# Two chained attention layers: table conversions on GpSimd, reciprocals widened earlier in a step, sums turned a step later

**Trace summary.** The page is one execution under the profiler, slowest core; times in us unless marked ns, Lnnn a source line. Parts: engine busy times, 40 slices in busy tenths (PEclk is TensorE's granted clock), DMA queues, the critical chain, the costliest instruction groups (busy, mean ns, idle before and its releaser), DMA issues.

```text
span 1023.8 us, 18630 instructions; the slowest of 8 cores (1002.0 to 1023.8 us)
## 1 busy us (share of the span) xinstructions
PE 943.9 (92%) x7007; PEld 307.7 (30%) x7007; DVE 783.8 (77%) x2014; ACT 623.5 (61%) x823; POOL 295.4 (29%) x330
## 2 busy tenths in 40 slices
PE   1899999999999999999989999989999999999997
PEld 0232223322232222223333334432333222322322
DVE  3967888888788888788875467877788898788653
ACT  1066777787777778678765565125545455466675
POOL 5101116283453636447311102035421001011100
PEclk9668999999899899899997689999999999999998
DMA  5000025410000100011015013223544555552570
GB/s 139 0 1 1 2 43 93 106 28 20 11 21 11 31 17 15 18 29 36 12 36 130 1 29 85 70 56 86 123 118 107 122 151 118 117 118 67 130 166 8
DMA packets 26865, 63.24 MB, mean 62 GB/s; under 512 B 10104, under 2 KB 10448, under 8 KB 26616
## 3 DMA queue, kind: packets, MB, share of 16 engines
q1 hardware_dynamic: 19448, 54.11, 22.7%
q0 software_dynamic: 7328, 7.94, 3.3%
HBM read 60.13 MB, written 1.87 MB: 61 GB/s over the span
## 4 chain that ended last, share of the span: by engine, by line
PE 76%; DVE 16%; ACT 3%; issue 3%; DMA 1%; POOL 0%; SPq 0%; ACTq 0%; DVEq 0%; POOLq 0%
PE P L1069 21%; PE P L976 13%; PE P L1046 7%; DVE maxes L1491 7%; PE P L1093 6%; PE P L988 6%; PE P L1024 4%; DVE junk L1514 3%; PE P L1153 3%; PE P L1062 2%; PE P L995 2%; ACT probs L1327 2%; PE P L1029 2%; PE P L1130 1%; PE P L1173 1%
## 5 line engine op out<-in xcount | busy, mean ns | idle before, releaser
L1327 ACT ACTIVATE probs<-P 128x896 f32<-128x896 f32 (+1 forms) x560 | 479.1, 878 | 222.5 <-PE P L1046 129.8
L1491 DVE TENSOR_REDUCE maxes<-P 128x1 f32<-128x392 f32 (+1 forms) x800 | 403.2, 557 | 86.4 <-PE P L976 84.7
L1069 PE MATMUL P<-probs,vals 128*17 128x224 f32 (+2 forms) x2912 | 292.0, 475 | 0.2 <-ACT probs L1327 0.2
L1514 DVE CUSTOM_DVE_ANT_1 junk<-P,mstage 112x392 bf16<-112x392 f32 x448 | 232.2, 563 | 60.2 <-PE P L988 54.4
L976 PE MATMUL P<-keys,q_stack 24*128 24x392 f16 (+1 forms) x800 | 192.4, 363 | 21.0 <-DVE maxes L1491 11.7
L976 PEld LDWEIGHTS P<-keys,q_stack 24*128 24x128 f16 (+1 forms) x800 | 55.4, 92 | 260.6 <-DVE maxes L1491 140.2
L1029 PE MATMUL P<-q_two,keys 25*128 25x448 f16 x672 | 132.7, 386 | 0.0
L825 POOL TENSOR_SCALAR high<-projected,marks 128x448 f16<-128x448 f32 (+1 forms) x33 | 45.5, 1378 | 241.3 <-ACT projected L1336 240.8
L988 PE MATMUL P<-keys,q_stack 48*112 48x392 f16 x448 | 95.1, 375 | 12.6 <-DVE maxes L1514 9.0
L1046 PE MATMUL P<-bstage,flip 112*56 112x448 f16 (+1 forms) x616 | 94.5, 390 | 0.0
L1336 ACT ACTIVATE projected<-P,biases 128x448 f32<-128x448 f32 (+2 forms) x72 | 44.7, 623 | 54.3 <-PE P L1093 52.8
(11 more groups left out here) (155 smaller groups left out, 827.2 us busy)
## 6 DMA issues: line engine op xcount, KB each, us to landing
mstage<-t_bf SPq DMA_DIRECT2D x64, 343.0 KB
bstage<-t_hi SPq DMA_DIRECT2D x12, 514.5 KB
bstage<-t_lo SPq DMA_DIRECT2D x12, 514.5 KB
mstage<-t_back SPq DMA_DIRECT2D x8, 686.0 KB
lone<-t_lone SPq DMA_DIRECT2D x16, 257.2 KB
rwide<-d_rden POOLq DMA_DIRECT2D x11, 224.0 KB, 5.0
sums<-d_rden POOLq DMA_DIRECT2D x11, 224.0 KB, 5.0
wg<-in_wg POOLq DMA_DIRECT2D x6, 386.0 KB, 5.1
```

The lines of the kernel that those rows point to most:

```text
L1069: last = mm(P[32 * h:32 * h + HD + 1, PV, own], table[:, kt, h, :], probs[:, REAL[s] % 3, h, own], start=kt == 0 and part == 0, stop=kt == ...
L1327: A(probs[:, n % 3, 2 * p:2 * p + 2, 0:w], P[:, bank:bank + 2, 0:w], ACT.Exp).then_inc(exp_done, 1)
L1491: V.tensor_reduce(out=maxes0[0:size, unit.i % 2, t, HALVES[r], c:c + 1], in_=P[0:size, bank_of(job), 0:HALF], op=ALU.max, axis=AX.X).then_ ...
L1514: V.tensor_tensor_reduce(out=junk[:, PLAN.nth[job] % 3, 0:KC].rearrange("q (n a) -> q n a", n=W), in0=P[0:QT, bank_of(job), 0:KC].rearrang ...
```

**Old kernel.**

| | before |
|---|---|
| time, three runs | 1013.03, 1017.58 (median), 1025.65 us |
| profiled execution: its time / its span on the slowest core | 1025.55 / 1023.8 us |
| span of the eight cores | 1002.0 to 1023.8 us |
| TensorE (PE) busy | 943.9 us, 92% |
| VectorE (DVE) busy | 783.8 us, 77% |
| ScalarE (ACT) busy | 623.5 us, 61% |
| GpSimd (POOL) busy | 295.4 us, 29% |
| chain that ended last | PE 76%, DVE 16%, ACT 3% |

**Computes.**

```python
# layer 0: queries at 56x56, keys and values of the 3x3 stride-2 pooled image (28x28 = 784 keys)
attn = softmax(einsum('bnd,bdk->bnk', q, k2) / temperature)      # 8 heads x 2 mixture parts
attn = (attn * pi.reshape(-1, 1, 1)).reshape(B * N_HEAD, m, N, N2).sum(1)
out = einsum('bnk,bvk->bnv', attn, vt)                           # then 1x1 conv, batch norm, + x
# layer 1: layer norm over channels, 8 heads, all 3136 keys
h = leaky(einsum('ijc,dc->ijd', rel, w0) + b0)                   # bias network on relative positions
h = leaky(einsum('ijc,dc->ijd', h, w1) + b1)
bias = einsum('ijc,hc->ijh', h, w2) + b2
attn = stable_softmax(einsum('bhdi,bhdj->bhij', q, k) * scale + bias)
out = einsum('bhij,bhdj->bhdi', attn, v)                         # then 1x1 conv, + residual
```

**Patch.** The conversion of a finished network round into its three tables moves from VectorE to GpSimd; the 21 network jobs are laid over 24 steps. On ScalarE an "e" job (the widening) comes right after the sums' copy, between a step's two exponentials, instead of behind both. The sums of direct units are turned one step later (but for the last unit), and unit 22 goes by way of DRAM. Steps with eight first passes give two to the next step, the odd bands' multiplication (and with it their output job) comes three steps earlier, the query projections of bands 0, 2 and 4 a step later, and the bridge has 16 steps instead of 17.

```diff
-DIRECT, STAGGER = 22, 4
+DIRECT, STAGGER = 23, 4
-BRIDGE = 17
+BRIDGE = 16
...
     if i >= DIRECT:
-        at["turned"] = max(at["copied"], before.get("spread", 0))
+        at["turned"] = max(at["copied"] + (i < FIRST1 - 1), before.get("spread", 0))
...
-    follow("multiplied", at["widened"] + gap)
+    follow("multiplied", at["widened"] + gap - (3 if gap == 7 and UNITS[i].u % 2 else 0))
...
+        self.singles = {s: [("c", g, r) for g in self.pairs[s, "a"] if not g[0].biased for r in range(4)] for s in range(-PRE, LAST)}
+        for s in range(-PRE, END0):
+            if len(self.singles[s]) == 8:
+                self.singles[s + 1] += self.singles[s][6:]
+                self.singles[s] = self.singles[s][:6]
...
-            at = self.start(i - 1) - (4 if unit.biased else 6 + AHEAD) + (i == 0)
+            at = self.start(i - 1) - (4 if unit.biased else 6 + AHEAD) + (i == 0 or (i < FIRST1 and unit.i > 0 and unit.u in (0, 2, 4)))
...
         for n in range(len(NET)):
-            put(n, "b", "n", n)
+            put(n + n // 6, "b", "n", n)
...
-        singles = [("c", g, r) for g in groups if not g[0].biased for r in range(4)]
+        singles = self.singles.get(s, [])
... # GpSimd
+            def network(job):
+                n = job[1]
+                r, depth = NET[n]
+                if depth < 2:
+                    return
+                pool.wait_ge(net_act, n + 1)
+                made = back(r)[:, ::-1, :]
+                hi, bf, lo = (tab[:, r * TC:(r + 1) * TC].rearrange("p (x y) -> p x y", y=SPAN) for tab in (tab_hi, tab_bf, tab_lo))
+                G.tensor_copy(hi, made).then_inc(table_made, 1)
+                G.tensor_copy(bf, made).then_inc(table_made, 1)
+                pool.wait_ge(table_made, 3 * r + 1)
+                G.tensor_tensor(lo, made, hi, ALU.subtract).then_inc(table_made, 1)
...
+                        elif job[0] == "n":
+                            network(job)
... # ScalarE
-                        elif what[0] == "j":
+                        elif what[0] == "j" and not (sums_from and what[1][0] == "e"):
                             serve(what[1])
                         if what == sums_from:
                             take_sums(s)
+                            for job in PLAN.jobs[s, "b"]:
+                                if job[0] == "e":
+                                    serve(job)
... # VectorE: network(job) returns at depth 2; the two copies and the subtraction are gone
```

More of the change, by code:

```diff
@@ L1639, in network @@
                 r, depth = NET[n]
+                if depth == 2:
+                    return
                 dve.wait_ge(net_act, n + 1)
[L1641 to L1652, removed]
+                if r:
+                    dve.wait_ge(net_mm, NET.index((r - 1, depth + 1)) + 1)
+                V.scalar_tensor_tensor(out=lots[:, 3 + depth, 0:TC], in0=lots[:, depth, 0:TC], scalar=0.1,
+                                       in1=lots[:, depth, 0:TC], op0=ALU.mult, op1=ALU.max).then_inc(net_dve, 1)
             own, partner = slice(B_LOG, B_LOG + 4), slice(B_LOG + 4, B_LOG + 8)
```

**Forecast.** TensorE was taken to set the pace in the unbiased attention layer (first 500 us), VectorE close behind. The sum was 1017.6 - 5 - 5 - 2 - 1 = about 1005 us, 1.2% faster, with 8 times in 10 between 993 and 1017.

**After the run.** Faster: a run takes 2.6% less time than it did.

The changed kernel takes 996.59 us (median of six runs, 990.68 to 1002.01), against 1025.4 us for six runs of the kernel before (1013.03 to 1028.4; the three known at first had a median of 1017.58). The ratio is 0.9742, with a 95% interval of 0.9705 to 0.978: faster by 2.6%, some 26 us. The ratio is taken over the executions in the fast state alone, so it stands for some 26 us where the medians of all six lie 28.8 us apart. The profiled execution took 990.68 us, with a span of 988.9 us on its slowest core and 980.2 to 988.9 us over the eight.

The account below looks back on a forecast made before the run.

Parts of the forecast that it names:

- The likeliest class: Whole kernel: time within 2% of before, chance 0.83; faster by over 2% had 0.14, slower by over 2% 0.03.
- Converting the tables on GpSimd: Bias network stretch: about half of VectorE's 9.7 us of table conversions won, 5 us; nothing gained where VectorE has room.
- Widening earlier and turning later: Between 400 and 640 us: takes most of TensorE's 7.6 us of waits; 5 us, since the second exponential is pushed back.
- Unit 22 by way of DRAM: Direct path: taking one unit out saves its wait and eight small matmuls, some 2 us by estimate.
- The placement of projections, outputs and first passes: Splitting the four steps with eight score passes, and shifting projections: worth about 1 us.
- the way to the other side: Last units and bridge: later turning delays layer norm, TensorE idles at low clock, gains are eaten, leaving 1024 us.
- the later layer norm: Last units: later turning of the sums delays their layer norm, part of the case leaving 1024 us.
- the idle bridge at a low clock: Shortened bridge: TensorE idles and its granted clock stays low, part of the case leaving 1024 us.
- the bridge has one step fewer: Bridge: the same work in one step fewer, worth nothing.

**Why the prediction was right in direction and half too small.**

The time, 996.59 us, lay in the stated range of 993 to 1017, below the 1005 given as likeliest. The likeliest class, within 2%, was wrong: the kernel became 2.6% faster (ratio 0.9742, 0.9705 to 0.978), more than twice the 1.2% forecast.

**The main cause is the part on the sums of the last unbiased units, and within it the place of the widening.** This part widens a unit's reciprocals on ScalarE between a step's two exponentials, turns the sums a step later, and sends unit 22 by way of DRAM. Put alone into the kernel before, with the bridge of 16 steps, it brings 1.55% (ratio 0.9845) of the 2.6%; put back alone in the changed kernel, it costs 1.2% (0.9858 for 0.9742). Put back one at a time, this part, the tables and the placement of jobs cost 1.2, 0.7 and 0.3%, 2.1 of the 2.6 together. ScalarE copies the shifted queries of each unit of layer 0 once, which marks the units in the traces; unit 28 is the first of layer 1. From unit 21's copy to unit 28's, layer 0's last group and the bridge, a core that took 214.4 us takes 200.5; with the part alone in the kernel before, the eight cores take 201.0 to 206.4. With nothing but the widening back behind both exponentials, the same stretch takes 207.8 to 212.3 us on the eight cores, for 199 to 202 in the changed kernel, and the kernel 1007.68 us (0.9835, 0.9744 to 0.9926, which overlaps the interval of the change).

**Converting the tables on GpSimd was predicted at 5 us: the mechanism held, and the size came near.** The sum took half of the conversions' 9.7 us, as nothing is gained where VectorE has room. Before, TensorE and VectorE took turns on the chain that ended last there, and the conversions were 7.9% of it. With the conversions back on VectorE the kernel takes 1004.18 us, 0.7% more, or 7 us (0.9812 for 0.9742; the intervals overlap, the traces of the stretch do not: 101.8 to 107.3 us on the eight cores, against 91.5 to 94.0 with GpSimd). The stretch of the network (units 0 to 4) went from 99.8 us to 93.8 on one core of each kernel, and is 92.9 with the 21 network jobs back in 21 steps.

**Widening earlier and turning later was predicted at 5 us, and unit 22 at 2 more: this is the step that failed.** The sum counted TensorE's own waits for widened reciprocals and copied sums (7.6 us) as the most that could be had, and took off a part for the later second exponential. Between units 21 and 28 the change brought 13.9 us, and the part alone 13.4 on five of the eight cores. The waits did shrink as forecast: between 400 and 640 us from 5.5 to 1.3 us for the widening, from 2.1 to 0.4 us for the copied sums, and all of TensorE's idle time in the stretch fell by 8.0 us, from 16.2 to 8.2. What was left out, but for unit 22's 2 us, is its busy time, which fell by 5.8 us: 3.5 of them between units 24 and 25, from where work went away (16 spreading matmuls lay there before, none after, as unit 22 needs none and unit 23's come later), and 1.9 in the bridge, where the granted clock rose from 0.92 to 1.00.

What a late widening costs beyond the wait is seen with the widening alone put back. In one step compared in both forms, TensorE ran nothing for 1.51 us and VectorE, whose multiplication reads what TensorE spreads, for 2.17; with the early one it was 0.70 and 1.16. From unit 25 to unit 28 a core took 142.2 us for 133.6, and of these 8.6 us only 2.5 are idle time of TensorE. For the rest it was busy longer, at a granted clock of 0.88, 0.89 and 0.98 in the three stretches, against 0.93, 1.00 and 1.00 with the early one. Where the stretch from unit 25 to 26 kept the full clock on one core in the late form, it took 25.6 us, and 27.8 where part of it was at half; the early form takes 23.9 at full clock. So the late form costs 1.7 us there at full clock, and the lower clock 2.2 more.

That the wait brings the lower clock about is not shown: on the core that kept the full clock the wait was 1.51 us as well, and in the kernel before, which widens late too, the clock was 0.94 and 1.00 between units 25, 26 and 27 on six of eight cores, and 0.78 and 0.76 on the slowest. The Trainium skill, "TensorE: Matmul & The Clock Gate", section "Part 1: The HAM clock gate (the "warmup" mystery)", says that activity releases a clock of 1.2 GHz to 2.4 GHz. The traces agree on the two levels: the granted clock in them is half or full, 0.50 for the 6.8 us that began 0.8 us after the wait of 1.51 us, say, and 1.00 for the 99 us before. They differ on activity: on one core of the changed kernel the clock was half for 23.9 us in which TensorE was busy throughout.

**Unit 22 by way of DRAM was predicted at 2 us: the kernel's time shows nothing of it.** With that unit alone put back on the direct path the kernel took 994.55 us (0.9704, 0.9627 to 0.9782), no slower than with it by DRAM. The 3.1 us that its turn and spread cost between units 24 and 25 (22.0 for 18.9) come back in part in the bridge (79.2 for 80.9): going by DRAM delays layer norm of the second band, and the key projections with it, into the bridge. Cores that kept the full clock from unit 21 to 28 took 201.7 us with the unit direct and 198.9 with it by DRAM, so some 2.8 us are there to be had; but only one core of the changed kernel kept it, and the medians of the eight are 202.1 and 200.6.

**The placement of projections, outputs and first passes was predicted at 1 us.** With it put back the kernel takes 998.49 us, 0.27% more (0.9769 for 0.9742, intervals overlapping). It is not without effect on TensorE's order: a step without a job feeds its values matmul in two halves round the score passes, and 101 steps do so for 84. Units 7 to 14 and 14 to 21, taken together, were 241.7 us before and 240.3 after on one core of each kernel, the latter at a lower clock (0.97 and 0.94 against 0.99 and 0.97). At the full clock the new order took 115.9 and 116.9 us for the two, in the run with the widening alone back; on the slowest core of the changed kernel, at 0.90 and 0.89, it took 124.9 and 127.0. What the order gave, the clock took back.

**Of the way to the other side, the later layer norm came and the idle bridge at a low clock did not.** The later layer norm shows in the 1.8 us that the bridge is shorter with unit 22 direct. The bridge got shorter all the same, from 84.6 to 80.9 us on the cores compared, as its clock rose from 0.92 to 1.00; on other cores of the changed kernel it took up to 84.0 us, at 0.96. That the bridge has one step fewer was put at nothing, and gave next to nothing: with 16 steps and the part on the sums put back it took 84.3 us.

One guess about the level failed too, and it brought the time into the range by luck: 1017.6 us was the median of three runs, and six have 1025.4. The same gains and the same range counted from there would have given some 1012 us and a lower end of 1001, above the 996.59 measured.

What stays open: turning the sums a step later was not tried by itself. Late widening brings the stretch to about 209 us and a direct unit 22 to about 202; the rest up to 214.4 belongs to the later turn or to the parts together. With the late widening 4.9 us of this rest lie between units 24 and 25 (18.9 us for 23.8), where the spreads of units 22 and 23 lay before.

**What to carry to other kernels.**

A small operation on an off-path engine that TensorE waits for should go ahead of the long operation that nobody awaits as soon, here 0.62 us ahead of 0.91 us. Price such a wait by TensorE's busy time and granted clock in the stretch behind it as well, and not by its idle row alone: here 2.5 us of 8.6 were idle. Moving a job to a sparser place pays only if the place it goes to has room: the work taken off layer 0's last group came back in part in the bridge.

**What the runs showed of the hardware that was not expected.**

The clock did not fall only where TensorE stood idle for long. On core 0 of the changed kernel it was half for 23.9 us from 277.0 us on and for 27.3 us from 399.9 us on, and TensorE was busy for all of the first and for 27.1 us of the second. The windows round them:

```profile
250.00:300.00 50.00, 47.97 (x370) 14.23 (x366) 36.16 (x77) 33.14 (x42) 21.53 (x25) 0.77 0.07 16
...
400.00:450.00 50.00, 49.28 (x357) 13.26 (x357) 36.11 (x76) 30.36 (x39) 20.04 (x22) 0.73 0.09 20
```

At a clock of 0.77 and 0.73, 370 and 357 matmuls ran in 50 us, where the neighbouring windows at 1.00 ran 476 and 446. TensorE's busy time is no smaller at half clock, so it does not show such a loss; the clock column and the count do. TensorE had idled 1.16 us until 2.1 us before the first fall, and the second began at the end of a wait of 1.49 us. On core 3 of the same execution the same two waits took 1.14 and 1.47 us; after the first the clock stayed full to the end of the first window and beyond, after the second it was half for 6.8 us. So the cores of one execution differ by 8 to 9 us in one group of heads: 117.3 to 124.9 us for units 7 to 14, 118.2 to 127.0 for units 14 to 21. Why the clock falls so long was not settled.

GpSimd and VectorE also met in the moved conversions. The leaky step of the network reads two tensors from SBUF on VectorE, with a median of 616 ns in both kernels. Beside GpSimd's subtraction it took 1.30 us on core 5:

```profile
91.91 1.03 POOL L856 TENSOR_TENSOR bstage<-mstage,bstage 128x448 f16<-128x448 f32 x1
92.12 1.30 DVE L1668 SCALAR_TENSOR_TENSOR bstage<-bstage 128x448 f32<-128x448 f32 x1
```

It ends 0.48 us after GpSimd's operation (93.42 against 92.94). Two of the 14 were that long, some 0.7 us each over the median. Such meetings are not new: in the kernel before the step took 0.97 and 0.86 us on core 3 beside a GpSimd operation with two inputs. The Trainium skill, "SBUF — State Buffer", section "Who interferes with whom", says that a VectorE instruction with two inputs in SBUF contends with a GpSimd instruction that reads SBUF. The trace agrees: 1.30 us against a median of 616 ns.
